# Inverse roots by a power instruction on GpSimd, and causal zeroing of probabilities in place of mask products

## The diff under test

Roots: VectorE makes `var + eps` and GpSimd raises it to -0.5 in one instruction; seeds and Newton rounds go everywhere, also those that were on VectorE. Mask: for batches 0 to 6 of both narrow layers the turned scores are made without the triangle product; GpSimd zeroes the upper triangles of the probabilities of rounds 0 (2048 elements per partition) and 1 (1024), VectorE those of round 2 by a minimum with a tile of large numbers and zeros. Batch 7 keeps its products. `weighted(b, 1)` moves behind the turns of the norm and the queries.

```diff
-        def seed(dve, variance, lo, hi, at):
...
-        def root(dve, lo, hi, ln):
...
+        def shift(dve, variance, lo, hi):
+            dve.tensor_scalar(veps[:, lo:hi], variance, EPS, None, ALU.add).then_inc(veps_ready, 1)
+
+        def root(pool, lo, hi, ln):
+            pool.wait_ge(zeros_done, 1)
+            pool.wait_ge(veps_ready, ln + 1)
+            pool.tensor_tensor(rstd[:, lo:hi], veps[:, lo:hi], minus_half[:, lo:hi], ALU.pow).then_inc(root_ready, 1)
...
+        def keep_second(dve, A, b):
+            dve.wait_ge(n_exp, 3 * A.g(b) + 3)
+            dve.wait_ge(keep_ready, 2)
+            diag = narrow_slot(b, 2).rearrange("p r (s n) -> p (r s) n", s=2)[:, :, P:2 * P]
+            dve.tensor_tensor(diag, diag, keep[:].unsqueeze(1).broadcast_to([P, 8, P]), ALU.min).then_inc(n_keep[1], 1)
+
+        def keep_causal(pool, A, b, half_):
+            pool.wait_ge(n_exp, 3 * A.g(b) + 2 + half_)
+            diag = narrow_slot(b, 1 + half_).rearrange("p r (s n) -> p (r s) n", s=2)[:, :, P:2 * P]
+            pool.affine_select(diag, diag, [[0, 8], [1, P]], ALU.is_ge, 0.0, base=0, channel_multiplier=-1)\
+                .then_inc(n_keep[half_], 1)
+
+        def keep_causal_rest(pool, A, b):
+            pool.wait_ge(n_exp, 3 * A.g(b) + 1)
+            diag = narrow_slot(b, 0).rearrange("p r (s n) -> p r s n", s=4)
+            pool.affine_select(diag, diag, [[0, 16], [1, P]], ALU.is_ge, 0.0, base=0, channel_multiplier=-1)\
+                .then_inc(n_keep_rest, 1)
...
-                    for r in range(4):
+                    masked = b == BATCH - 1
+                    for r in range(4 if masked else 0):
                         pe.matmul(bank[4 + r][:], triB[:, 0, :], identB[:].unsqueeze(1).broadcast_to([P, 4, P]),
                                   start=True, stop=False)
...
-                    for r in range(4):
+                    for r in range(4 if masked else 0):
                         diag = bank[at + r][:].rearrange("p (s n) -> p s n", s=2)[:, :, P:2 * P]
                         last = pe.matmul(diag, triB[:, 0, :], identB[:].unsqueeze(1).broadcast_to([P, 2, P]),
...
             def weighted(b, half_):
-                pe.wait_ge(n_exp, 3 * A.g(b) + 2 + half_)
+                if b == BATCH - 1:
+                    pe.wait_ge(n_exp, 3 * A.g(b) + 2 + half_)
+                else:
+                    pe.wait_ge(n_keep_rest, kept(A, b) + 1)
+                    pe.wait_ge(n_keep[half_], kept(A, b) + 1)
...
                 if b >= 0:
                     weighted(b, 0)
-                    weighted(b, 1)
                 if m < BATCH:
                     turn_norm(m)
...
                     turn_queries(n)
                 if b >= 0:
+                    weighted(b, 1)
                     turn_back(b, 0)
...
+                if 0 <= b < BATCH - 1:
+                    keep_second(dve, A, b)
                 if b >= 0:
                     finish(b, 0)
...
                 if m < BATCH:
-                    rsqrt(pool, 0, TPB, A.ln + m)
+                    root(pool, 0, TPB, A.ln + m)
+                    if 0 <= b:
+                        keep_causal_rest(pool, A, b)
                     if not biased_kind:
                         own_parts(m)
                     else:
                         bias_residual(m)
+                    if 0 <= b:
+                        keep_causal(pool, A, b, 0)
                     key_forms(m)
                     own_values(m)
```

More of the change, by code:

```diff
@@ L40 @@
 PENALTY = 1.0e6
-RSQRT_SEED = float(0x5F3759DF)
-NEWTON = 3
-LN_CHAIN = 4 * NEWTON
 WIDE_LOADS = {"rows": 5, "keys": 4}
@@ L64, in __init__ @@
         self.after = dict(base, ctx=base["ctx"] + BATCH, xn=base["xn"] + TPB * BATCH, ln=base["ln"] + BATCH,
-                          stat=base["stat"] + 7 * BATCH, stages=base["stages"] + 1)
+                          stat=base["stat"] + 4 * BATCH, stages=base["stages"] + 1)
 class Narrow:
@@ L111, in build @@
         mv = sb("mv", [P, TILES, 2])
[L112 to L115, removed]
+        veps, minus_half = sb("veps", [P, TILES]), sb("minus_half", [P, TILES])
         scratch = sb("scratch", [P, 8])
         rstd = sb("rstd", [P, TILES])
-        ntmp = sb("ntmp", [P, TILES])
         ctxT_in = sb("ctxT_in", [P, SEQ])
@@ L139, in build @@
         zero1 = sb("zero1", [P, 1])
+        keep = sb("keep", [P, P])
         halves = xnT_all[:].rearrange("p (a n) -> p a n", a=2)
@@ L187, in build @@
         early_step = sem("early_step")
-        seed_ready = sem("seed_ready")
-        newton_step = sem("newton_step")
+        veps_ready, root_ready = sem("veps_ready"), sem("root_ready")
         xn_ready = sem("xn_ready")
@@ L197, in build @@
         n_biased, n_added, n_added0 = sem("n_biased"), sem("n_added"), sem("n_added0")
+        n_keep, keep_ready = [sem("n_keep1"), sem("n_keep2")], sem("keep_ready")
+        n_keep_rest = sem("n_keep0")
         wq_ready = sem("wq_ready")
@@ L240, in build @@
             onesB=onesB, w_in=w_in, const_in=const_in, stat_step=stat_step,
-            seed_ready=seed_ready, newton_step=newton_step, xn_ready=xn_ready, stage_done=stage_done,
-            setup_done=setup_done, seed=seed, root=root, own_wait=own_wait, scratch=scratch, early_step=early_step)
+            root_ready=root_ready, xn_ready=xn_ready, stage_done=stage_done,
+            setup_done=setup_done, shift=shift, root=root, own_wait=own_wait, scratch=scratch, early_step=early_step)
         zero = {k: 0 for k in ("ctx", "xn", "ln", "stat", "stages")}
@@ L264, in build @@
         S["W1ALL"] = W1ALL
+        S["loaded"] = [x_in, x_rest_in, rowmask_in, const_in]
         ffn = feed_forward(nc, ctx, sb, sem, S, w)
@@ L357, in narrow_steps, with kept @@
             return range(-1, BATCH)
+        def kept(A, b):
+            return (BATCH - 1) * A.number + b
+        def keep_second(dve, A, b):
[10 more added lines that the diff above has]
+            pool.wait_ge(n_exp, 3 * A.g(b) + 1)
+            diag = narrow_slot(b, 0).rearrange("p r (s n) -> p (r s) n", s=4)
+            pool.affine_select(diag, diag, [[0, 16], [1, P]], ALU.is_ge, 0.0, base=0, channel_multiplier=-1)\
+                .then_inc(n_keep_rest, 1)
         def score_banks(first):
@@ L476, in turned_scores @@
                                              KV[rows, b % 2, half_, P:2 * P],
-                                             QA[rows, 2 * half_:2 * half_ + 2, 0:P], start=False, stop=half_ == 1)
+                                             QA[rows, 2 * half_:2 * half_ + 2, 0:P],
+                                             start=not masked, stop=not masked or half_ == 1)
                 else:
@@ L489, in turned_scores @@
                     half_ = k - 1
+                    masked = b == BATCH - 1
                     for r in range(4):
                         rows = slice(32 * r, 32 * r + 32)
-                        pe.matmul(bank[at + r][:], KV[rows, b % 2, half_, 0:P], QA[rows, 2 * half_:2 * half_ + 2, :],
-                                  start=True, stop=False)
-                    for r in range(4):
+                        last = pe.matmul(bank[at + r][:], KV[rows, b % 2, half_, 0:P],
+                                         QA[rows, 2 * half_:2 * half_ + 2, :], start=True, stop=not masked)
+                    for r in range(4 if masked else 0):
                         diag = bank[at + r][:].rearrange("p (s n) -> p s n", s=2)[:, :, P:2 * P]
@@ L684, in narrow_scalar @@
                 if b >= 0:
-                    for half_ in range(2):
-                        heads_out(b, half_)
+                    heads_out(b, 0)
                 if m < BATCH:
@@ L692, in narrow_scalar @@
                     queries_out(n)
+                if b >= 0:
+                    heads_out(b, 1)
                 if biased_kind and m < BATCH:
@@ L707, in normalise @@
             def normalise(m):
-                dve.wait_ge(newton_step, LN_CHAIN * (A.ln + m + 1))
+                dve.wait_ge(root_ready, A.ln + m + 1)
                 if m >= 1:
@@ L833, in narrow_vector, with narrow_pool @@
             dve.nop().then_inc(stage_done, 1)
-        def narrow_pool(pool, A):
+        def narrow_pool(pool, A, following):
             biased_kind = A.kind == "bias"
@@ L893, in narrow_pool @@
             if not A.stages:
-                pool.memset(c15[:], 1.5).then_inc(zeros_done, 1)
+                pool.memset(minus_half[:], -0.5).then_inc(zeros_done, 1)
+            root(pool, 0, TPB, A.ln)
+            if not A.stages:
                 pool.memset(zero1[:], 0.0).then_inc(zeros_done, 1)
@@ L897, in narrow_pool @@
                 clear(pool, A)
+                pool.memset(keep[:], BIG).then_inc(keep_ready, 1)
+                pool.wait_ge(keep_ready, 1)
+                pool.affine_select(keep[:], keep[:], [[1, P]], ALU.is_ge, 0.0, base=0, channel_multiplier=-1)\
+                    .then_inc(keep_ready, 1)
             if not A.stages:
@@ L915, in narrow_pool @@
```

(57 more changed lines are left out.)

3 lines of the change are left out of this document (1 added, 2 removed).

## What the kernel has to compute

```python
x = x + _L0_xattn_ref(_layernorm(x), ctx_1024, ctx_1024)          # narrow, "raw"
x = x + _L0_ffn_ref(_layernorm(x), ...)                           # ternary weights
x = x + _L1_xattn_ref(_layernorm(x), ctx_1024, mask, ...)         # wide, 16 heads of 64
x = x + _L1_ffn_ref(_layernorm(x), ...)                           # product keys, batch norm
x = x + _L2_xattn_ref(ctx_1024, _layernorm(x), ...)               # narrow, "bias"
x = x + _L2_ffn_ref(_layernorm(x), ...)                           # top-1 experts
x = x + _L3_xattn_ref(_layernorm(x), ctx_1024, ctx_1024, ...)     # wide
x = x + _L3_ffn_ref(_layernorm(x), ...)                           # top-2 experts
# narrow:  scores = q k^T * 8**-0.5; scores = where(key <= query, scores, -inf)
#          out = softmax(scores) @ v
```

## The kernel as it stood

| what | value |
|---|---|
| time, median of 3 runs | 1468.61 us (1464.5 to 1469.3) |
| time of the profiled execution | 1468.57 us |
| its span in the profile | 1466.8 us |
| busy PE / DVE / ACT / POOL | 1304.3 / 986.1 / 872.7 / 711.0 us |
| chain that ended last, by engine | PE 66%, DVE 13%, ACT 8%, issue 7%, POOL 4% |
| one step of the raw narrow layer, at 75 us | 16.48 us |
| one step of the bias narrow layer, at 856 us | 18.93 us |
| in a raw step: turned scores without mask, per round | 1.12 to 1.14 us |
| scores of round 2 with their mask | 2.04 us |
| `weighted`, one half | 1.5 us |
| turns of the norm and the queries | 1.24 us |
| inverse roots on VectorE | 11, each three Newton rounds |

### One profiled run, no edit

The page is one execution under the profiler, slowest core; times in us unless marked ns, Lnnn a source line. Parts: engine busy times, 40 slices in busy tenths (PEclk is TensorE's granted clock), DMA queues, the critical chain, the costliest instruction groups (busy, mean ns, idle before and its releaser), DMA issues.

```text
span 1466.8 us, 30541 instructions
## 1 busy us (share of the span) xinstructions
PE 1304.3 (89%) x9638; PEld 930.1 (63%) x9638; DVE 986.1 (67%) x3505; ACT 872.7 (59%) x1860; POOL 711.0 (48%) x968
## 2 busy tenths in 40 slices
PE   5998899999999778888887888859799999998998
PEld 2554457777777567777774455537577777776665
DVE  6567377667766689988985555523666667665566
ACT  3666556666666577877864666513566666664421
POOL 5442045555454399999983333041654444543300
PEclk9999999999999989999999999979899999999999
DMA  2007000000000200000000000052000000000000
GB/s 74 16 19 273 10 8 5 1 2 4 4 4 4 85 1 1 1 1 0 1 1 1 1 2 1 2 153 82 21 7 4 4 4 4 4 0 1 1 15 15
DMA packets 25758, 30.61 MB, mean 21 GB/s; under 512 B 4144, under 2 KB 21824, under 8 KB 25152
## 3 DMA queue, kind: packets, MB, share of 16 engines
q1 hardware_dynamic: 23056, 25.87, 5.5%
q0 software_dynamic: 1024, 2.10, 0.5%
q10 hardware_dynamic: 1584, 1.44, 0.4%
HBM read 24.29 MB, written 5.11 MB: 20 GB/s over the span
## 4 chain that ended last, share of the span: by engine, by line
PE 66%; DVE 13%; ACT 8%; issue 7%; POOL 4%; DMA 1%; DVEq 0%; ACTq 0%; SPq 0%; POOLq 0%
PE bank L1011 8%; PE bank L1046 8%; PE bank L1024 6%; PE bank L998 4%; PE bank L977 4%; DVE sb_both L2065 4%; PE bank L978 3%; PE bank L990 3%; PE bank L435 3%; PE bank L492 2%; ACT sb_KM L652 2%; ACT bank L1959 2%; PE bank L2582 2%; PE bank L2098 2%; PE bank L2099 2%
## 5 line engine op out<-in xcount | busy, mean ns | idle before, releaser
L1315 POOL TENSOR_TENSOR sb_both<-sb_both,sb_winv 128x512 f32<-128x512 f32 x256 | 261.0, 1041 | 321.6 <-DVE sb_winv L1227 321.6
L1117 ACT ACTIVATE sb_both<-sb_both,sb_wneg 128x256 f32<-128x256 f32 x512 | 253.0, 495 | 128.2 <-DVE sb_wneg L1221 128.2
L1991 POOL TENSOR_TENSOR sb_KM<-sb_OT 128x1024 f32<-128x1024 f32 x128 | 240.1, 1912 | 17.6 <-DVE sb_QT L2031 7.2
L1221 DVE CUSTOM_DVE_ANT_0 sb_both<-bank,sb_pen 128x256 f32<-128x256 f32 x512 | 182.1, 420 | 0.0
L1879 PE MATMUL bank<-sb_ident,sb_both 128*128 128x128 f32 x1024 | 137.8, 286 | 45.9 <-DVE sb_both L2065 23.6
L2065 DVE SCALAR_TENSOR_TENSOR sb_both<-sb_KM,sb_best,bank 128x1024 f32<-128x1024 f32 x128 | 158.6, 1273 | 14.4 <-ACT bank L1959 13.7
L1959 ACT ACTIVATE bank<-sb_KM 128x1024 f32<-128x1024 f32 x128 | 130.1, 1024 | 48.0 <-DVE sb_both L2065 32.7
L1879 PEld LDWEIGHTS bank<-sb_ident,sb_both 128*128 128x128 f32 x1024 | 119.4, 147 | 59.5 <-DVE sb_both L2065 33.0
L1024 PE MATMUL bank<-sb_ident,sb_both 128*128 128x128 f32 x1024 | 134.9, 275 | 16.8 <-DVE sb_QT L1234 14.4
L1024 PEld LDWEIGHTS bank<-sb_ident,sb_both 128*128 128x128 f32 x1024 | 118.8, 142 | 36.0 <-issue 22.3
L1011 PE MATMUL bank<-sb_KM 64*128 64x256 f32 x1024 | 130.1, 394 | 0.0
(11 more groups left out here) (319 smaller groups left out, 2543.8 us busy)
## 6 DMA issues: line engine op xcount, KB each, us to landing
sb_ctxT_in<-in_ctxT SPq DMA_DIRECT2D x24, 128.0 KB
routed_x<-sb_zrow SPq DMA_DIRECT2D x1, 1472.0 KB, 10.0
sb_W1ALL<-routed_x SPq DMA_DIRECT2D x5, 256.0 KB, 4.8
routed_out<-sb_both SPq DMA_DIRECT2D x5, 256.0 KB, 2.3
sb_XO<-in_ctx SPq DMA_DIRECT2D x8, 128.0 KB, 2.0
sb_WKQ<-in_WKQ SPq DMA_DIRECT2D x1, 1024.0 KB, 8.9
sb_F<-in_F SPq DMA_DIRECT2D x1, 1024.0 KB
sb_W1ALL<-in_ctxT SPq DMA_DIRECT2D x1, 1024.0 KB, 6.0
```

The source lines that it names most:

```text
L1117: last = act.activation(p, p, ACT.Exp, scale=-1.0, bias=wneg[:, t % 4, h, i:i + 1], accum_out=wsum[:, t % 4, h, i:i + 1])
L1221: dve.tensor_tensor_reduce(PRW[:, t % 4, h, i, :], s[:, h, i, :], mask, -1.0, BIG, ALU.add, ALU.min, wneg[:, t % 4, h, i:i + 1]).then_inc( ...
L1315: pool.tensor_tensor(p, p, winv[:, t % 4, :, i:i + 1].broadcast_to([P, 2, SEQ]), ALU.mult).then_inc(w_norm, 1)
L1991: pool.tensor_tensor(dst, s[:, h, 0, :].unsqueeze(2).broadcast_to([P, NK, NK]), s[:, h, 1, :].unsqueeze(1).broadcast_to([P, NK, NK]), ALU. ...
```

## A guess before measuring

The prediction took TensorE's program order, with two exponentials of 1.89 us per step, as the narrow layers' chain. From 1468.6 us it subtracted 7 for the masks and 12 for the roots: about 1449 us, range 1422 to 1474.

## On the chip

New time over old: 0.9841, so faster.

The changed kernel takes 1445.34 us, the median of four runs (1442.99 to 1449.02), against 1466.57 us for the kernel before over its four runs. The ratio is 0.9841, with a 95% interval of 0.9821 to 0.9861, so it is 1.6% faster.

The account below looks back on a forecast made before the run.

Parts of the forecast that it names:

- 7 us of it from the masks in the narrow layers: Narrow layers: taking mask products out of TensorE's chain saves 0.5 us per step over 14 steps, 7 us.
- 12 us from the roots: Starts and ends of parts: sum and power replace VectorE's 2.8 us from first seed operation to first normalisation, saving 12 us.
- the roots inside the attention layers: Roots within the attention layers: said to be hidden, so no gain was counted for them.
- The pace of the selection: GpSimd's zeroing in narrow steps: a pace between 1.5 and 2.0 ns an element; slower-selection rival at 3 ns, near 1499 us.
- the forecast's own sum: Per narrow step: 1.9 us of mask products removed, against a new wait for zeroing; net gain taken as 0.5 us.
- the first half of the weighted product starts late: Narrow steps: the half waits for GpSimd's zeroing of 3072 elements per partition, some 2.4 us late at 2.0 ns.
- 1.24 us of turns would fill the third exponential: Narrow steps: with the weighted product's second half moved back, 1.24 us of turns occupy TensorE during the third exponential.
- nine roots at 1.4 us: Starts and ends of parts: some nine of 11 roots lie on the path, saving perhaps 1.4 us each.
- 0.9 us for sum, power and crossings: Roots at starts and ends of parts: a sum, one power and two crossings should take about 0.9 us.

## Afterwards

### Why the prediction was right, and where its parts were wrong

The forecast was 1449 us, 7 us of it from the masks in the narrow layers and 12 us from the roots. Measured were 1445.34 us. The direction and the size held; the reasons held only in part, and the closeness of the total is partly luck. The roots alone gave 10.7 us, but more than half of that came from where the forecast had counted nothing. The zeroing and the move on top of them gave another 0.86 points, 12.6 us in place of 7, because a pace that was forecast too slow outweighed waits that were left out.

**The main cause.** The gain has two halves, and the second stands on the first. With the power roots alone the kernel is 0.7% faster (ratio 0.9927), with the zeroing alone 2.0% slower (1.0202), with both 1.6% faster (0.9841). The zeroing puts 3072 elements per step into GpSimd's queue ahead of the weighted product, and three Newton rounds of 3.2 us stand before them there. A power of 0.70 us in their place, in the 14 narrow steps only, takes the zeroing kernel from 1500.2 to 1460.7 us (0.9949). A raw step falls from 19.8 to 15.94 us; that is 3.9 us where the queue got 2.5 us shorter. The rest is TensorE's clock: with the Newton rounds TensorE stands still for 2.9 us in a raw step, and in most steps the granted clock then falls (0.54 from 82 to 84 us). The one regular raw step without a fall takes 18.21 us, 2.3 above 15.94, and the other 1.6 us are the price of the fall. In the bias layer, whose regular steps see no fall, a step goes from 20.5 to 18.13 us, 2.4 us. Powers in the other places, with VectorE's seed operations gone, give the rest, from 0.9949 to 0.9841. The forecast treated the two parts as a sum of independent terms and called the roots inside the attention layers hidden. They were hidden in the kernel before; the masks would have laid them bare. The forecast never asked what the masks would cost without the roots, and its total did not need it.

**The pace of the selection was mis-sized.** The forecast took between 1.5 and 2.0 ns an element, from instructions of 128 and 256 elements. The selection of 2048 took 2.005 us and that of 1024 took 1.090 us, so 0.89 ns an element and 0.18 us fixed. The trace before had a better row: GpSimd's scaling of 128x1024 (TENSOR_SCALAR, the operation that takes 556 ns for 128x256) takes 1.04 us in both kernels, 1.0 ns an element. Dividing the time of a short GpSimd instruction by its length charged its fixed part to the pace. The Trainium skill's "GPSIMD Engine Reference", section 4.1, calls one-input work there "roughly line-rate". The 0.89 ns agree: VectorE's maxima over 1024 elements take 1.21 us, 1.2 ns an element.

**Yet a step gained only 1.0 us**, where the removed mask products alone are 1.9 us. By the forecast's own sum a step is 2.1 us shorter, less what the first half of the weighted product starts late for want of zeroed probabilities. With 2.0 and 1.09 us for the two selections it would not be late at all, and the step some 2 us shorter. The rest is in the raw step at 61 us, by the timeline:

- TensorE waits 0.24 us ahead of the second scores and again ahead of the third, each time for VectorE's maxima; before, it waited once in this stretch, 0.59 us for an exponential. A shorter chain on TensorE met VectorE's own order, maxima, statistics, maxima. From the first scores to the end of the last turned ones the step is 1.67 us shorter, not 1.94.
- From the last turned scores to the next step's scores TensorE takes 6.22 us, 5.57 before. Of these, 0.53 are a wait for GpSimd's zeroing of round 1, which started 0.8 us behind its exponential: GpSimd was copying a normalisation that VectorE had just finished. The forecast had the two selections and this copy in its sum, and left out the rest of the queue: the first selection starts 1.06 us behind its exponential, because VectorE's sum and the power of 0.70 us come first, and GpSimd waits 0.40 us for the normalisation, which VectorE makes in 0.99 us beside the selection (0.61 before). Another 0.68 are from the end of the weighted product until ScalarE's copy lets the second turn back go, with 0.43 us of turns in it.

The move of the second half behind the turns is part of this gain. With the half put back, the kernel is 8 us slower, because TensorE then stands until VectorE has zeroed the third round. The forecast said that 1.24 us of turns would fill the third exponential. They do fill a wait, but another one: they run from 72.22 to 73.54 us, beside VectorE's zeroing of the third round (72.23 to 73.46), and the exponential had ended at 72.20.

**The roots' 12 us came out near 11, from another place.** The forecast put them at the starts and ends of parts, nine roots at 1.4 us. Four of the eleven work on fourteen columns, and there the power alone takes 2.59 us. At the end of the raw layer it is now 147.74 to 150.69 us from the sum to the first normalisation, 2.95 us, where it was 2.80 before; nothing was won. The forecast's 0.9 us for sum, power and crossings came from no row. It is near only for a root of two columns (1.05 us in the ternary part, 2.65 before) or of one (1.26, 2.58 before). What the forecast called hidden, the roots within the attention layers, carried more than half of the gain: in every wide batch VectorE's three seed operations stood between the statistics and its copy of turned probabilities that TensorE waits for. The kernel before, VectorE's timeline in a wide batch (start us, us, engine, line, operation):

```profile
267.92 0.17 DVE L215 TENSOR_SCALAR sb_veps<-sb_mv 128x2 f32<-128x2 f32 x1
268.00 0.16 DVE L216 TENSOR_SCALAR sb_vhalf<-sb_mv 128x2 f32<-128x2 f32 x1
268.19 0.17 DVE L218 TENSOR_SCALAR sb_vbits<-sb_veps 128x2 uint32<-128x2 uint32 x1
268.39 0.17 DVE L221 TENSOR_SCALAR sb_rstd<-sb_vbits 128x2 int32<-128x2 uint32 x1
268.63 0.69 DVE L1234 COPY sb_QT<-bank 128x512 f32<-128x512 f32 x1
```

and the same in the changed kernel:

```profile
267.60 0.17 DVE L210 TENSOR_SCALAR sb_veps<-sb_mv 128x2 f32<-128x2 f32 x1
267.84 0.69 DVE L1265 COPY sb_QT<-bank 128x512 f32<-128x512 f32 x1
```

From the sum to the copy it was 0.71 us and is 0.24, 0.47 less, and each batch became 0.48 us shorter. With three such instructions put back in 14 batches the kernel is 0.42 points slower, 6.2 us, which is 14 times 0.44. So this is shown, and GpSimd's freed time is not what these batches gained from. It leaves some 4.5 us for the boundaries, where the forecast had 12. Of the boundaries, the stretch with the batch norm's root of one column became 1.25 us shorter and the ternary part, with roots of two columns, 1.4 us.

**What went the other way and was not foreseen.** The raw layer as a whole became 2.4 us longer, from 145.35 to 147.74 us. Its first step took 24.3 us in place of 18.4: four score products that took 1.14 us before from 15.75 us on take 2.09 us until 31 us, the low one of TensorE's two clock levels. All six experiment kernels start with such a step (22.7 to 24.4 us), those with either part alone as well. Ten idle products ahead raised the clock for one group and did not hold it. It is not a later start: the kernel with the zeroing alone issues its first score products at 11.43 us, the one before at 11.37, after the same instructions on TensorE, and there too the next ones took 2.09 us. So some 5 us of the difference between the two traces may be the luck of the one trace of before rather than the change; how often the kernel before starts this way can't be told from one trace, and the cause stays open. The last two steps lost another 1.8 us against before (35.6 in place of 33.8 us). With the power roots alone they take 33.8 us as before, so this comes with the zeroing or the move; the granted clock is low from 137.6 to 141.0 us there, and how much of the 1.8 us is the clock is not shown. The bias layer's 5.4 us are net of a first step that took 19.85 us in place of 17.49, with a low clock from 786.1 to 792.9 us that the trace before does not have. The product-key part is 6.9 us shorter, but with the zeroing alone, which does not touch it, it was 3.5 us shorter too. About half of that is therefore not to be credited to the change. The mean granted clock in this part was 0.914 before, 0.934 with the zeroing alone and 0.941 after.

### What to carry to other kernels

Cost a queue, not an instruction: before work that others wait for goes onto a mostly idle engine, list what stands ahead of it there. Here 3.2 us of tiny instructions, made 0.70 us in 14 steps, decided between 2.0% slower and 0.5% faster, so two changes may have to be judged together. Tiny operations count most where an engine's next instruction is one that the bottleneck waits for, even deep inside a layer in which their own result is not urgent. Take an engine's pace from its longest instruction of the kind, since a short one carries a larger share of fixed cost. And look at single instructions before you read a mean: a group with a mean of 752 ns here held three at 0.56 us for one at 1.60 us in the raw steps.

### What the runs showed of the hardware

- GpSimd's power takes 0.56 us for one column, 0.70 for two and 2.59 for fourteen, so some 0.16 us a column above 0.4 us fixed. It suits few columns: at fourteen, sum, power and crossings take 2.95 us, and sum, seeds and nine Newton operations on VectorE took 2.80.
- VectorE and GpSimd slow each other down. A normalisation of 128x128 takes 0.34 us in the narrow layers before. In the changed kernel's raw steps the first of two takes 0.74 us, beside GpSimd's selection, and the second 0.33. The last of GpSimd's four 128x256 products (L863) takes 1.60 us in place of 0.56, beside VectorE's minimum of two tiles in SBUF. In the kernel with the power roots alone, without selections and minimum, no product takes over 0.58 us. The changed kernel's timeline (start us, us, engine, line, operation):

```profile
66.71 2.00 POOL L363 TENSOR_SCALAR_AFFINE_SELECT sb_KM<-sb_KM 128x2048 f32<-128x2048 f32 x1
68.06 0.74 DVE L729 TENSOR_SCALAR sb_xn<-sb_x,sb_mv,sb_rstd 128x128 f32<-128x128 f32 x1
72.23 1.23 DVE L350 TENSOR_TENSOR sb_both<-sb_both,sb_keep 128x1024 f32<-128x1024 f32 x1 [0.66 <-ACT sb_both L666]
72.28 1.60 POOL L863 TENSOR_SCALAR sb_QT<-sb_ctxT,sb_slabmask,sb_zero 128x256 f32<-128x256 f32 x1
```

- In the first microseconds of the changed kernel a 128x2 instruction on VectorE took as long as GpSimd's clearing of 128x4096 had left to run. VectorE's timeline, and then GpSimd's:

```profile
6.20 3.21 DVE L1412 TENSOR_SCALAR sb_notat<-sb_oneat 128x2 f32<-128x2 f32 x1
6.27 3.27 DVE L729 TENSOR_SCALAR sb_xn<-sb_x,sb_mv,sb_rstd 128x128 f32<-128x128 f32 x2
```

```profile
5.88 3.51 POOL L954 MEMSET sb_VP<- 128x4096 f32 x1
```

  The clearing ends at 9.39 us and the small instruction at 9.41. The Trainium skill's "SBUF — State Buffer", "Who interferes with whom", says that the two engines share a port pair, that an instruction of VectorE in a two-port mode and one of GpSimd block each other fully, the later one waiting, and that one with two SBUF inputs contends with GpSimd's reads. The small instruction, which ends 0.02 us behind the clearing, agrees, and so does the product of 1.60 us, which ends 0.42 us behind the minimum.
- With the zeroing alone, TensorE stood still for 2.9 us in each raw step, from 78.15 to 81.08 us for one, and the granted clock was 0.54 from 82 to 84 us. From 97.94 to 100.87 us it stood still as long, and the clock stayed at 1.00. The first step took 1.6 us more than the second.
